# Top-k search and gate of a perceiver's gated layer: from 64 partitions x 1376 columns to 128 partitions x 688 columns

## The diff under test

Units 0 to 687 of a token stay on its partition and units 688 to 1375 go to that partition plus 64, as they already stand in PSUM. Every operand of search and gate is 128 x 688 instead of 64 x 1376. A count is then the sum of the counts of two partitions: each half computes it for itself by an instruction that reads the other half's register column, so each step has one such instruction for either half, and one (`following`) for the next candidate. For ties the second half's number is lowered by what the first half's running sum ended with. Six pieces of 128 partitions are turned instead of eleven of 64, so w_down is loaded and turned in column tiles that lie within one half: 128, 128, 128, 128 and 112 columns of either half, and a last tile with the 48 left of both, by two loads. SiLU and the copy of up are one instruction each instead of two.

```diff
@@ -240,11 +240,11 @@
         oT = work[:, 3392:3392 + 512].rearrange("p (h t) -> p h t", h=8)
         lat = work[:, 3904:3904 + 256]
-        gs, up, mag = [work[0:T, i * I1:(i + 1) * I1] for i in range(3)]
-        junk = work[0:T, 3 * I1:3 * I1 + HALF].bitcast(BF16)
+        gs, up, mag = [work[:, i * HALF:(i + 1) * HALF] for i in range(3)]
+        junk = work[:, 3 * HALF:3 * HALF + CW].bitcast(BF16)
         sT = bitw[:, :, :].rearrange("p a n -> p (a n)")[:, 0:IT * T].rearrange("p (t n) -> p t n", t=IT)
-        hi16, lo16 = [bitw[0:T, :, :].rearrange("p a n -> p (a n)").bitcast(U16)[:, i * I1:(i + 1) * I1]
+        hi16, lo16 = [bitw[:, :, :].rearrange("p a n -> p (a n)").bitcast(U16)[:, i * HALF:(i + 1) * HALF]
                       for i in range(2)]
         o = 0
@@ -286,6 +286,7 @@
         d_wq0 = [sem(f"d_wq0_{k}") for k in range(KT)]
         d_wk, d_wv, d_wq, d_wo, d_late, d_out = [sem(n) for n in ("d_wk", "d_wv", "d_wq", "d_wo", "d_late", "d_out")]
         d_st = [sem(f"d_st{i}") for i in range(STG)]
+        d_wd_last = sem("d_wd_last")
         a_full = sem("a_full")
         scores_done, pt_done, o_done, w_done = [sem(n) for n in ("scores_done", "pt_done", "o_done", "w_done")]
@@ -330,6 +331,13 @@
         def tile_rows(t):
             return min(P, I1 - t * P)
+
+
+        down_blocks = (128, 128, 128, 128, 112)
+        DOWN_LAST = HALF - sum(down_blocks)
+
+        def down_rows(t):
+            return down_blocks[t // 2] if t < IT - 1 else 2 * DOWN_LAST
         splits = [(0, p) for p in range(NP)] + [(1, p) for p in range(NP)]
@@ -387,10 +395,16 @@
                 full(sp, stage_order[i - STG] if i >= STG else ("Q", 0, NP - 1))
                 dst = stage[:, i % STG, :]
-                if kind == "wd":
-                    r = tile_rows(t)
+                if kind == "wd" and t < IT - 1:
+                    r, o = down_rows(t), (t % 2) * HALF + (t // 2) * P
                     dst = dst.rearrange("p (a n) -> p a n", a=4)[:, :, 0:r]
-                    src = L0_attn_w_down[:, t * P:t * P + r].rearrange("(a p) n -> p a n", p=P)
+                    src = L0_attn_w_down[:, o:o + r].rearrange("(a p) n -> p a n", p=P)
+                elif kind == "wd":
+                    both_halves = dst.rearrange("p (a h n) -> p a h n", a=4, h=2)
+                    sp.dma_start(both_halves[:, :, 0, :], L0_attn_w_down[:, HALF - DOWN_LAST:HALF]
+                                 .rearrange("(a p) n -> p a n", p=P)).then_inc(d_wd_last, 16)
+                    dst = both_halves[:, :, 1, :]
+                    src = L0_attn_w_down[:, I1 - DOWN_LAST:I1].rearrange("(a p) n -> p a n", p=P)
                 else:
                     w = {"wg": L0_attn_w_gate, "wu": L0_attn_w_up, "w12": L0_ffn_w12, "w3": L0_ffn_w3}[kind]
                     r = tile_rows(t) if kind in ("wg", "wu") else P
@@ -605,7 +619,9 @@
                 kind, t = name
                 i = staged[name]
                 pe.wait_ge(d_st[i % STG], 16 * (i // STG + 1))
-                r = P if kind in ("w12", "w3") else tile_rows(t)
+                if name == ("wd", IT - 1):
+                    pe.wait_ge(d_wd_last, 16)
+                r = P if kind in ("w12", "w3") else down_rows(t) if kind == "wd" else tile_rows(t)
                 a = take(name)
                 for k in range(KT):
                     if kind == "wd":
@@ -784,11 +800,12 @@
             for name in fills["search"]:
                 general(name)
             pe.wait_ge(s_done, 1)
-            for n, ts in enumerate((range(8), range(8, IT))):
+            for n, blocks in enumerate((range(4), range(4, 6))):
                 a = take(("sT", n))
-                for t in ts:
-                    r = tile_rows(t)
-                    mm = pe.transpose(a[0:r, (t % 8) * T:(t % 8 + 1) * T], gs[:, t * P:t * P + r], ident[0:T, 0:T])
+                for c in blocks:
+                    r = (down_blocks + (DOWN_LAST,))[c]
+                    o = sum(down_blocks[:c])
+                    mm = pe.transpose(a[0:r, (c % 4) * P:(c % 4 + 1) * P], gs[:, o:o + r], ident)
                 mm.then_inc(a_full, 1)
             emptied(pe, ("sT", 0))
             emptied(pe, ("sT", 1))
@@ -796,7 +813,7 @@
             emptied(pe, ("wd", IT - 1))
             pe.wait_ge(w_read, 1)
             for t in range(IT):
-                r, half = tile_rows(t), t % 2
+                r, half = down_rows(t), t % 2
                 mm = pe.matmul(bankW[half * T:(half + 1) * T, :], sT[0:r, t, :], dT[0:r, t, :],
                                start=(t < 2), stop=(t >= IT - 2))
             mm.then_inc(w_done, 1)
@@ -989,7 +1006,7 @@
                     r = name[1]
                     copy(name, bWT[:, :, r * P:(r + 1) * P], a[:, :].rearrange("p (k n) -> p k n", k=KT))
                 elif kind == "wd":
-                    r = tile_rows(name[1])
+                    r = down_rows(name[1])
                     copy(name, dT[0:r, name[1], :], a[0:r, :])
                 elif kind in ("w12", "w3"):
                     dst = (w12T if kind == "w12" else w3T)[:, :, name[1] * P:(name[1] + 1) * P]
@@ -1060,15 +1077,11 @@
                 general(name)
             act.wait_ge(gate_done, 1)
-            for h in range(2):
-                act.activation(gs[:, h * HALF:(h + 1) * HALF].rearrange("p (c n) -> p c n", c=2),
-                               bankS[h * T:(h + 1) * T, :, 0:CW], ACT.Silu).then_inc(silu_done, 1)
-            act.wait_ge(silu_done, 2)
+            act.activation(gs.rearrange("p (c n) -> p c n", c=2), bankS[:, :, 0:CW], ACT.Silu).then_inc(silu_done, 1)
+            act.wait_ge(silu_done, 1)
             act.activation(mag, gs, ACT.Abs).then_inc(mag_done, 1)
             act.wait_ge(up_done, 1)
-            for h in range(2):
-                act.activation(up[:, h * HALF:(h + 1) * HALF].rearrange("p (c n) -> p c n", c=2),
-                               bankTO[h * T:(h + 1) * T, :, 0:CW], ACT.Copy).then_inc(up_copied, 1)
+            act.activation(up.rearrange("p (c n) -> p c n", c=2), bankTO[:, :, 0:CW], ACT.Copy).then_inc(up_copied, 1)
             for name in fills["search"]:
                 if name == ("K", 1, 1, 0):
                     split_hi(1, 1, "V")
@@ -1156,8 +1169,8 @@
                 if name in norms:
                     norm(name)
-            pool.wait_ge(silu_done, 2)
-            pool.wait_ge(up_copied, 2)
+            pool.wait_ge(silu_done, 1)
+            pool.wait_ge(up_copied, 1)
             pool.tensor_tensor(up, up, gs, ALU.mult).then_inc(gu_done, 1)
             for name in fills["search"]:
                 if name == ("K", 1, 1, 0):
@@ -1403,35 +1416,49 @@
             hi_half, lo_half = [gs.bitcast(U16).rearrange("p (n two) -> p n two", two=2)[:, :, i] for i in (1, 0)]
-            cand, cnt, flip, tie = sm(100, 1, T), sm(101, 1, T), sm(102, 1, T), sm(103, 1, T)
-            low, need = sm(104, 1, T), sm(105, 1, T)
-            dve.wait_ge(silu_done, 2)
+            cand, cnt, flip, tie, low, need, following = [sm(100 + i) for i in range(7)]
+            halves = (slice(0, T), slice(T, P))
+
+            def both(ins):
+
+                ins(halves[0], halves[1])
+                link(ins(halves[1], halves[0]))
+
+            dve.wait_ge(silu_done, 1)
             link(dve.tensor_scalar(hi16, hi_half, 0x7FFF, None, ALU.bitwise_and))
             link(dve.memset(cand, float(1 << 14)))
             for bit in range(14, -1, -1):
                 step, after = float(1 << bit), float(1 << (bit - 1)) if bit else 0.0
-                link(dve.tensor_scalar(junk, hi16, cand, 0.0, ALU.is_lt, ALU.add, accum_out=cnt))
-                link(dve.tensor_scalar(flip, cnt, float(KDROP), step, ALU.is_ge, ALU.mult))
-                link(dve.scalar_tensor_tensor(out=cand, in0=cand, scalar=after, in1=flip,
-                                              op0=ALU.add, op1=ALU.subtract))
+                dve.tensor_scalar(junk, hi16, cand, 0.0, ALU.is_lt, ALU.add, accum_out=cnt)
+                link(dve.tensor_scalar(following, cand, after, None, ALU.add))
+                both(lambda own, other: dve.tensor_scalar(flip[own, :], cnt[own, :], cnt[other, :], float(KDROP),
+                                                          ALU.add, ALU.is_ge))
+                link(dve.scalar_tensor_tensor(out=cand, in0=flip, scalar=-step, in1=following,
+                                              op0=ALU.mult, op1=ALU.add))
             link(dve.tensor_scalar(junk, hi16, cand, 0.0, ALU.is_lt, ALU.add, accum_out=cnt))
-            link(dve.tensor_scalar(need, cnt, -1.0, float(KDROP), ALU.mult, ALU.add))
+            both(lambda own, other: dve.tensor_scalar(flip[own, :], cnt[own, :], cnt[other, :], -1.0,
+                                                      ALU.add, ALU.mult))
+            link(dve.tensor_scalar(need, flip, float(KDROP), None, ALU.add))
             link(dve.tensor_scalar(lo16, lo_half, 0xFFFF, None, ALU.bitwise_xor))
```

(36 more changed lines are left out.)

## The program it belongs to

```python
def _L0_attn_ref(x, w_gate, w_up, w_down):          # x: (2, 32, 512), normalised
    s = jax.nn.silu(jnp.einsum('bsh,ih->bsi', x, w_gate))
    B, S, I = s.shape                               # I = 1376
    k = int(0.5 * I)
    _, idx = jax.lax.top_k(-jnp.abs(s), k)
    flat = s.reshape(B * S, I)
    rows = jnp.arange(B * S)[:, None]
    flat = flat.at[rows, idx.reshape(B * S, k)].set(0.0)
    s = flat.reshape(B, S, I)
    s = s * jnp.einsum('bsh,ih->bsi', x, w_up)
    return jnp.einsum('bsi,hi->bsh', s, w_down)
```

## Where the time went without the edit

| what | value |
|---|---|
| time, median of 3 runs | 497.44 us (494.01 to 497.69) |
| span of the profiled execution | 494.6 us |
| PE busy over the span | 441.7 us (89%) |
| DVE busy over the span | 233.4 us (47%) |
| search over the upper 16 bits (199.48 to 238.01) | 38.53 us, PE busy 38.53 |
| between the searches (238.01 to 242.40) | 4.39 us, PE busy 4.39 |
| search over the lower 16 bits (242.40 to 278.73) | 36.33 us, PE busy 18.67 |
| last count and threshold (278.73 to 281.15) | 2.42 us, PE busy 0 |
| mask, ties and gate (281.15 to 291.06) | 9.91 us, PE busy 0 |
| w_down product (from 293.46) | 8.31 us |
| granted PE clock, 245 to 260 / 260 to 270 / 270 to 290 / 290 to 300 / 300 to 310 | 1.00 / 0.77 / 0.50 / 0.53 / 1.00 |

### Its profile

How to read it: one execution, slowest core, us unless ns; L and a number is a source line. 1 busy time by engine, 2 the same in 40 slices (tenths; PEclk the granted TensorE clock), 3 DMA queues, 4 the chain that set the end, 5 groups by cost and what they waited for, 6 DMA issues and landing times.

```text
span 494.6 us, 7397 instructions
## 1 busy us (share of the span) xinstructions
PE 441.7 (89%) x2856; PEld 331.2 (67%) x2856; DVE 233.4 (47%) x496; ACT 175.3 (35%) x517; POOL 78.9 (16%) x89
## 2 busy tenths in 40 slices
PE   6999999999999799999991039999999999999984
PEld 5596894795796676799990016577656866865652
DVE  4213232233133442899999962133542443643555
ACT  3312412322322434557672002136436326343020
POOL 4311011011012002214032001030133004000001
PEclk9999999999999899999997558999999999999998
DMA  8953302900930983045306000595646513040000
GB/s 302 365 204 114 142 1 85 342 2 1 313 112 5 340 250 119 3 122 154 125 6 235 14 2 0 172 357 195 234 121 225 188 52 119 2 170 1 0 1 11
DMA packets 40290, 64.37 MB, mean 130 GB/s; under 512 B 2398, under 2 KB 20990, under 8 KB 40256
## 3 DMA queue, kind: packets, MB, share of 16 engines
q1 hardware_dynamic: 39776, 63.64, 37.4%
q10 hardware_dynamic: 224, 0.23, 0.2%
q0 software_dynamic: 256, 0.04, 0.0%
HBM read 63.77 MB, written 0.13 MB: 129 GB/s over the span
## 4 chain that ended last, share of the span: by engine, by line
PE 67%; DVE 22%; DMA 4%; ACT 2%; issue 2%; SPq 1%; POOL 1%; POOLq 0%; DVEq 0%
PE bankA L520 28%; PE bankTO L697 6%; PE bankW L714 6%; DVE work L1428 5%; PE bankA L500 5%; DVE work L1414 5%; PE bankS L668 5%; PE bankTO L677 3%; DMA wq_sb<-in_L_attn_w_gate 2%; DMA wq_sb<-in_L_xattn_Wq 2%; DVE small L1416 2%; PE bankW L800 2%; PE bankA L614 2%; PE bankA L565 1%; PE bankTO L701 1%
## 5 line engine op out<-in xcount | busy, mean ns | idle before, releaser
L520 PE MATMUL bankA<-wv_hi,ctx_hi 128*128 128x256 f32 x256 | 74.7, 292 | 0.0
L520 PE MATMUL bankA<-wv_hi,ctx_lo 128*128 128x256 f32 x256 | 72.4, 283 | 0.0
L520 PE MATMUL bankA<-wv_lo,ctx_hi 128*128 128x256 f32 x256 | 72.4, 283 | 0.0
L520 PEld LDWEIGHTS bankA<-wv_hi,ctx_hi 128*128 128x128 f32 x256 | 49.0, 192 | 3.1 <-issue 2.6
L520 PEld LDWEIGHTS bankA<-wv_lo,ctx_hi 128*128 128x128 f32 x256 | 49.1, 192 | 0.6 <-issue 0.5
L520 PEld LDWEIGHTS bankA<-wv_hi,ctx_lo 128*128 128x128 f32 x256 | 49.0, 192 | 0.0
L946 ACT ACTIVATE knat<-bankA 128x128 f32<-128x128 f32 x64 | 16.9, 288 | 66.6 <-PE bankA L520 66.6
L1202 DVE COPY kv<-bankA 128x512 f32<-128x512 f32 (+1 forms) x22 | 14.8, 678 | 50.7 <-PE bankA L520 45.6
L520 PE MATMUL bankA<-wk_hi,ctx_hi 128*128 128x256 f32 x128 | 37.1, 290 | 0.0
L697 PE MATMUL bankTO<-work,kv 128*128 128x128 f32 x256 | 35.7, 283 | 1.0 <-ACT work L1018 0.8
L520 PE MATMUL bankA<-wk_lo,ctx_hi 128*128 128x256 f32 x128 | 36.2, 283 | 0.0
(11 more groups left out here) (229 smaller groups left out, 868.0 us busy)
## 6 DMA issues: line engine op xcount, KB each, us to landing
wo_sb<-in_L_xattn_Wo SPq DMA_DIRECT2D x8, 2048.0 KB, 9.0
wq_sb<-in_L_xattn_Wq SPq DMA_DIRECT2D x7, 2048.0 KB, 8.8
wk_in<-in_L_xattn_Wk SPq DMA_DIRECT2D x8, 512.0 KB, 7.3
wv_in<-in_L_xattn_Wv SPq DMA_DIRECT2D x8, 512.0 KB, 8.2
wq_sb<-in_L_ffn_w SPq DMA_DIRECT2D x12, 256.0 KB, 3.6
wq_sb<-in_L_attn_w_gate SPq DMA_DIRECT2D x10, 256.0 KB, 5.4
wq_sb<-in_L_attn_w_up SPq DMA_DIRECT2D x10, 256.0 KB, 6.1
wq_sb<-in_L_attn_w_down SPq DMA_DIRECT2D x10, 256.0 KB, 4.1
```

The costliest lines, as they stand in the source:

```text
L520: mm = pe.matmul(dst, st(a, k), mv(b, k), start=(k == 0 and n == 0), stop=(k == KT - 1 and n == 2))
```

## Measured

Faster: a run takes 3.9% less time than it did.

The kernel after takes 476.84 us (median of four runs, 476.19 to 477.95) against 496.08 us for the kernel before (four runs, 494.01 to 497.69). The ratio is 0.961, with a 95% interval of 0.9584 to 0.9637: 19 us less. The profiled execution has a span of 474.4 us, 20.2 less than the one of before.

What follows compares the result with a forecast made beforehand. VectorE was taken to bound the kernel's end, with TensorE waiting 30.0 us for it. Terms of 31.5 us less and 10.7 more gave 21 us less: 476 us expected, 8 times in 10 between 471 and 482.

Steps and rivals of the forecast that it cites:

- TensorE's wait as the limit: At the kernel's end: TensorE waits 30.0 us for VectorE's gated rows, so savings count almost one for one; wait shrinks to about 9.
- A pass and the gate's operations: Search and gate on VectorE: a pass 1637 ns to about 0.92 us, 33 passes minus 23.7 us; gate's full-width operations minus 4.3.
- The cost of the split: Search on VectorE: 0.3 us a step net, 9.5 us; outside counts, tie correction and a copy 1.2; together 10.7 more.
- The strongest way to a slower kernel: Short operations reading the other 64 partitions' column cost 0.65 us instead of 0.2; 66 add 30 us, 505 us; slower: 0.02.
- The holds by POOL: VectorE beside POOL: halving POOL's 3.17 us product of gate and up gives about 1.4 us; other collisions stay.
- The w_down product: TensorE's last work: stays at 8.3 us, since its clock will still have fallen before it resumes.
- The sum: All terms on VectorE's path to the end: 31.5 us less, 10.7 more, so 21 us less.
- The new w_down tiles: Loading and turning w_down: the tiles stay eleven and off the path.

## Review

### Why the prediction was right

**The main cause.** VectorE's 33 counting passes over the gate values became 0.71 us shorter each (1637 to 929 ns, 1376 to 688 columns), and TensorE had been standing still for 30.0 us at the end of that search, so their time reached the end of the kernel. It was shown by the kernel before with nothing changed but the passes, which read 688 of the 1376 columns: 471.3 us against 497.4. The whole change gives less, 476.8 against 496.1, because the split into two halves costs more (12.0 us) than the halved gate, its preparation and the SiLU save (about 6 us).

**TensorE's wait as the limit: right.** It was put at 30 us shrinking to about 9; it shrank to 11.6. The limit behind it is real: with 16 of the changed kernel's 31 search steps left out, about 29 us of VectorE's work, it took 465.5 us and not some 448, because then TensorE's filling work ended last.

**A pass and the gate's operations: right.** They were scaled by columns from two sizes of one operation (1582 ns at 1376, 679 at 512, 1.045 ns a column). That gave 0.92 us for a pass (measured 0.929) and minus 0.71 us for a two-tensor operation (1582 to 874 ns). VectorE: DVE Perf Modes, section on the SBUF-source errata, in the Trainium skill gives (N + 151) / 0.96 ns for an fp32 addition of two tensors of N columns; for 688 that is 874 ns, and the trace agrees for a multiplication (874 ns).

**The cost of the split: sized 1.3 us too small.** Two short operations a step to add the halves' counts, one for the next candidate, the counts outside the loops, the tie correction and one more copy were put at 10.7 us. They cost 12.0: 10.5 in the 31 steps (a step of 2.05 and 2.11 us fell to 1.70 and 1.72, and 0.71 of that is the pass) and about 1.5 outside. The strongest way to a slower kernel was that a register column read from the other 64 partitions costs 0.65 us; it costs 0.21, and without the addition of the halves the changed kernel took 466.6 us, 10 to 11 less, of which 8.8 are the addition.

**The holds by POOL: a step that missed, though its size is small.** A hold is the time by which a VectorE operation lasts longer because a wide operation of POOL is running. The prediction took POOL's halved product to give 1.4 us and the other collisions to stay. The hold behind the product shrank by 2.2 us (2.84 to 0.68). The others grew from 6.6 to 8.2, since their place is not fixed: POOL's last wide operation, behind which a short operation had lost 0.8 us, now ran at 264.59 to 266.93 us, and the scan that wanted to start at 264.63 lost 2.2 us, so that it took longer over 688 columns (3.75 us) than over 1376 (3.02). All in all 9.4 us of holds became 8.9, a gain of 0.5 instead of 1.4. With the short operations rewritten to read one tensor the changed kernel took 473.6 us: their holds, 4.7 us, were gone though POOL's wide operations ran beside them, and the other two holds went because those operations no longer met a wide one.

**The w_down product: missed, by 0.9 us the other way.** It was to stay at 8.3 us, as the clock would have fallen before TensorE resumed. The clock did fall (0.50 from 265 to 275 us), but it was back at full 6.8 us after TensorE resumed instead of 8.4, so the product took 7.38 us.

**The sum.** Search, gate, SiLU and the added copy gave 18.2 us where 20.8 to 21 were forecast. The profiled execution is nonetheless 20.2 us shorter: 0.9 from the clock, and 1.2 because it came to the SiLU earlier. That last part can't be credited to the search: in the profiled executions of seven kernels whose work up to there is the same, the SiLU starts between 196.7 and 200.1 us, and TensorE's waits for loads ahead of it differ alike (3.9 to 4.9 us for the first constants, 2.0 to 3.2 us for a tile of the gate's weights). Whether the change moves this start at all was not tried. By the medians the gain is 19.2 us, so the forecast of 476 is met to 1 us partly by luck, by misses that cancel.

**The new w_down tiles: off the path, as forecast.** The kernel before with those tiles alone took 496.8 against 497.4 us, ratio 0.9991 with an interval of 0.9971 to 1.001.

### What to carry to other kernels

When a per-row search occupies only 64 of 128 partitions, lay half of the columns on the others: here a pass fell from 1.64 to 0.93 us. But count the operations that join the halves in every step, since they are paid per step and not per column (here 0.28 us against 0.71 saved). Before that, look at how long the engine behind it waits: this gives about the most that any speed-up can bring (here 30 us, of which 11.6 are left, and up to 3 us more where TensorE's clock then stays up). When VectorE's program is made of many short instructions beside wide operations of POOL, the instruction's form decides whether it is held. Weigh both sides: here the one-tensor forms cost 3.4 us more in all and saved 4.7 us of holds on the short operations, about 1.3 us net. The rest of what that kernel gained came from where its other operations happened to fall.

### What the runs showed of the hardware

- A wide tensor_tensor of POOL (688 columns or more) holds back, until it ends, a VectorE operation with two tensor inputs even when that has a single column (0.16 us became 2.23), and also one-tensor operations that run at more than a column a nanosecond: the 16-bit comparison over 688 columns, 0.40 us undisturbed, took 2.42, and, in the kernel whose halves search for themselves, the fp32 comparison over 688 columns 2.56 instead of 0.58. It does not hold back the counting passes (929 ns every time), nor short fp32 operations with one tensor and one or two register columns (0.43 and 0.21 us while POOL's 2.37 us ran). POOL's own 128x4 tensor_tensor, 1.01 us, held nothing: a two-tensor operation at 247.03 us, in the midst of one, took its 0.16 us. It goes the other way too: started 0.1 us behind VectorE's scan, that operation of POOL took 2.29 us. SBUF — State Buffer, section "Who interferes with whom", in the Trainium skill says that VectorE and GpSimd share one pair of ports as an exclusive lock for a whole instruction, taken by operations with two SBUF inputs and by two-port modes; the traces agree for POOL's wide operations and show no hold by its 128x4 ones.
- A form with two register columns costs 0.05 us more than one with two tensors (214 against 160 ns for the same update).
- TensorE's clock was back at full between 5.1 and 8.6 us after it resumed, in five executions with a pause of 5.5 us or more ahead (8.4, 6.8, 6.3, 5.1 and 8.6 us); after a pause of 1.1 us it had not fallen. The same 22 matmuls took 6.68 to 8.31 us behind the pauses, and 5.34 at full clock: up to 3 us of a difference between two kernels can come from there.
